# A decoder's feed-forward hands normed and turned tokens, and split weights, to the attention behind it

## The chip, the core and the metric

One core of one Trainium2 chip runs the whole program in one launch. The metric is device time in microseconds; the kernel before and the kernel after are both judged by the median of their runs. The profile is one execution taken by the hardware profiler. Engines are TensorE (PE, with PEld for its weight loads), VectorE (DVE), ScalarE (ACT), GpSimd (POOL) and SyncE (SP), which issues the DMAs.

## What is computed

Two decoder layers over 2048 tokens of 512 features, all in fp32: each layer is an attention, a cross attention and a feed-forward, each behind a layer norm and added to `x`.

```python
x = x + L0_attn(norm(x), ...)            # "gqa" block
x = x + L0_xattn(norm(x), ctx, ...)      # "xat" block
x = x + L0_ffn(norm(x), c1, c2, w1, w2t) # "ffn" block
x = x + L1_attn(norm(x), Wqkv, Wo)       # "two" block, first half (ALiBi, causal)
x = x + L1_xattn(norm(x), ctx, ...)      # "two" block, second half
x = x + L1_ffn(norm(x), ...)             # "two" block, experts
```

The feed-forward that the change touches is sparse: `inter = xf @ c1.T @ c2.T` picks by argmax one of each 32 of 1792 hidden columns, and only the picked columns of `relu(w1 x)` reach `w2`:

```python
idx = argmax(inter.reshape(-1, 56, 32)) + arange(0, 1792, 32)
h   = relu(w1[idx] . xf);   out = sum_k h[k] * w2t[idx[k]]
```

## The kernel before

`X` stays on the chip for the whole program, 16 tiles of 128 tokens; four tiles are a group of 512 tokens. Each block of the program ends with a barrier of all engines. A product in fp32 is made of three products of a high and a low half: the high half is a rounded copy (ScalarE), the low half the rest (VectorE or GpSimd), hi·hi + hi·lo + lo·hi (`products`, L104).

**Layer norm** (`LayerNorm`). For a group: `vector_stat` per tile, `vector_var`, `scalar_sd`, `vector_xn` per tile (VectorE), then `tensor_turn` turns a tile on TensorE into a PSUM bank (L208), `scalar_hi` copies the high half `xnT_hi` (L220), `vector_lo` subtracts for `xnT_lo` (L226). The first group of a block goes tile by tile (`vector_first`, `scalar_first_sd`).

**Feed-forward** (`sparse_ffn`). A pass is one group, so there are four passes; the middle ones run in hardware loops. A pass has 16 units (`NU`): tile `t` = u // 4, quarter `q` = u % 4 of the hidden columns (448). Its head is `project_r`, twelve products with `c1` into bank H[0]; ScalarE's `keep_r` (L1250) and VectorE's `low_r` (L1326) make `rT`. Per unit:

- TensorE: `rank_product` into I[u % 2] (L1454), the `H` product of twelve (L104) into H[u % 2], two units later the turn of the kept columns into TP[u % 2] (L1486), four units later `second` (L1432), nine or twelve products into Y.
- VectorE: block maximum (L1358), equality (L1360), then behind GpSimd's ranking (L1303) a second maximum (L1368) and equality (L1370), and `h_kept` (L1379); later `hT_lo` (L1389) and, per tile, the sum to `X` (L1404; the last tile's L1332).
- ScalarE: `hT_hi` (L1281). It waits for the turn, and from the third unit on for `second` of two units earlier, which read the same buffer.

Each engine has its order written out by hand as a loop over s. At the end of a pass the next group is turned in banks I: tiles 0, 1 at s = 16 and tiles 2, 3 at s = 17, before `second` of units 12 and 13; tile t + 2 waits for `xnT_lo` of tile t, whose bank it takes. `project_r` of the next group stands between `second` of units 14 and 15, and the next pass begins with two rank products. The last pass turns nothing.

**Attention** (`small_attention`, block "two"). SP issues the weights `k`, `q`, `v`, `o`, two halves of a mask and of the ALiBi table. ScalarE makes their high halves (`weight_hi`, L579), GpSimd the low ones (`weight_lo`, L661; four pieces of `q`). TensorE turns the first group, makes `k`, `q0`, `q1` in banks G0, G1, G0; ScalarE keeps `k` in four masked copies `Kbd` (L525) and each query (L533). Then slots follow, a score pair each: scores (L1010), VectorE adds the table (L758) and takes maxima (L764), GpSimd shifts (L673), ScalarE exponentials (L550), VectorE sums (L783) and inverts, GpSimd normalises (L682), three slots later the turn (L1021) and `PT` (L556), then the values. Slots also hold the next group's work (`attention_plan`): in slot 0 `q2`, `q3`; in slot 1 `vt` and the turns of tiles 0 and 1; in slot 2 `vp` (its copy is `Vbd`, L544) and tiles 2 and 3; in slot 3 the next `k` and `q0`. ScalarE's order at the head of the block before:

```python
weight_hi(0, "q0"); keep((0, "x3"))
for name in ("q1", "q2", "q3", "v", "o"):
    weight_hi(0, name)
for item in order[ST:len(first)]:      # k, q0, q1
    keep(item)
```

Of the kernel before, what the change touches and what calls it, by code (L numbers as in the profile page):

```python
# [25 lines left out]
P = 128  # L26
D = 512
# [30 lines left out]
class Signals:  # L58
# [7 lines left out]
    def get(self, name, per, passes):  # L66
        sig = Sig(self.sems[name], self.total[name], per)
        self.total[name] += per * passes
        return sig


class Memory:
# [14 lines left out]
    def sig(self, name, per=1, passes=NST):  # L87
        return self.signals.get(name, per, passes)
# [25 lines left out]
class LayerNorm:  # L114
# [5 lines left out]
    def __init__(self, mem, X, ident, eps, wrap=0, width=STOK, xn=None, by_tile=False, groups=NST):  # L120
# [8 lines left out]
        self.hi = mem.sb("xnT_hi", [P, KC, width + wrap], F32R)  # L129
        self.lo = mem.sb("xnT_lo", [P, KC, width + wrap], F32R)  # L130
        passes = groups - 1 if by_tile else groups
        self.stat = mem.sig("ln_stat", ST + ST + 1, passes)
        self.sd_ready = mem.sig("ln_sd_ready", 1, passes)
        if by_tile:
            self.stat.base -= self.stat.per
            self.sd_ready.base -= self.sd_ready.per
            self.first_stat = mem.sig("ln_first_stat", len(self.FIRST), 1)
            self.first_sd = mem.sig("ln_first_sd", ST, 1)
        self.xn_ready = mem.sig("xn_ready", ST, groups)
        self.turned = mem.sig("xn_turned", ST, groups)  # L140
        self.hi_ready = mem.sig("xnT_hi_ready", ST + (1 if wrap else 0), groups)
        self.lo_ready = mem.sig("xnT_lo_ready", ST + (1 if wrap else 0), groups)
# [99 lines left out]
def small_attention(nc, signals, kinds, X, consts, drams, prefix, early=None, out=None):  # L242
# [14 lines left out]
    with ExitStack() as ctx:  # L257
        mem = Memory(ctx, nc, prefix, signals)
        parts = 1 if sign else 2
        Wq = [mem.sb(f"Wq{n}", [P, KC, D], F32R) for n in range(parts)]  # L260
        Wk = [mem.sb(f"Wk{n}", [P, KC, P], F32R) for n in range(parts)]
        Wv = [mem.sb(f"Wv{n}", [P, KC, P], F32R) for n in range(parts)]
        Wo = [mem.sb(f"Wo{n}", [P, KC, D], F32R) for n in range(parts)]
        rk = mem.sb("k_raw", [P, KC, P])
        rq = mem.sb("q_raw", [P, KC, D])
        rv = mem.sb("v_raw", [P, KC, P])
        ro = mem.sb("o_raw", [P, KC, D])
        ln = LayerNorm(mem, X, ident, eps, by_tile=True, groups=NX)
# [15 lines left out]
        oh = mem.sb("oT_hi", [P, 2, KC, P], F32R)  # L284
# [25 lines left out]
        w_landed = [mem.sig(f"weight_landed_{n}", 16, 1 if sign else 3) for n in range(4)]  # L310
        w_hi = mem.sig("weights_hi", 4 if sign else 24, 1)
        w_lo = mem.sig("weights_lo", 0 if sign else 22, 1)
# [67 lines left out]
        first = ["x0", "x1", "x2", "x3", "k", "q0", "q1"]  # L380
# [73 lines left out]
        def _(eng):  # L454
# [8 lines left out]
            for n in range(3):  # L463
                load_weight(0, n)
            if sign:
                load_x(eng, X, drams[0]["x"], 1, 2).then_inc(x_second.sem, 16)
# [39 lines left out]
        def _(eng):  # L506
# [87 lines left out]
            ln.scalar_first_sd(eng, 0)  # L594
            ln.scalar_first_sd(eng, 1)
            keep((0, "x0"))
            ln.scalar_first_sd(eng, 2)
            keep((0, "x1"))
            ln.scalar_first_sd(eng, 3)
            weight_hi(0, "k")  # L600
            keep((0, "x2"))
            if sign:
# [20 lines left out]
            for s in range(SLOTS):  # L623
# [33 lines left out]
        def _(eng):  # L657
# [81 lines left out]
        def _(eng):  # L739
# [106 lines left out]
            ln.vector_first(eng, [bank_of[0, f"x{t}"] for t in range(ST)])  # L846
            if sign:
                weight_sum(0, sum_k)
# [230 lines left out]

def attention_plan(groups, experts):  # L1080
# [61 lines left out]
def sparse_ffn(nc, signals, X, consts, a):  # L1142
# [5 lines left out]
    with ExitStack() as ctx:  # L1148
        mem = Memory(ctx, nc, "ffn", signals)
        W1 = [mem.sb(f"w1_{n}", [P, KC, INTER], F32R) for n in range(2)]  # L1150
# [3 lines left out]
        room = mem.sb("weights_raw", [P, ROOMS, 2 * D])  # L1154
        rank = mem.sb("block_rank", [P, BLK])
        ln = LayerNorm(mem, X, consts["ident"], consts["eps"], by_tile=True)
# [43 lines left out]
        w_hi = mem.sig("weights_hi", len(pieces), 1)  # L1200

# [1647 lines left out]
```

## Time and profile before

| | us |
|---|---|
| median of 3 runs | 2316.43 (2316.27 to 2316.84) |
| profiled execution | 2314.49 |
| its span, first to last instruction | 2312.7 |
| TensorE busy | 2214.8 (96%) |
| VectorE busy | 1375.7 (59%) |
| ScalarE busy | 1016.1 (44%) |
| GpSimd busy | 884.9 (38%) |
| mean granted TensorE clock | 0.99 |

Times in a profile's rows count from the first instruction. A matmul's end is modelled and overlaps the next one's start, so the distance from start to start is what products cost in a stream. In a row of the timeline the bracket at the end is the engine's idle time before the row and what ended it; `x4` is the number of instructions merged into the row. 1.00 of the granted clock is 2.4 GHz, 0.50 is 1.2 GHz.

### The profile page before, as it was taken

How to read it: one execution, taken by the hardware profiler on the slowest of the kernel's cores; microseconds unless marked ns; L12 is line 12 of the kernel's file. 1: busy time of each engine (PE TensorE's matmuls, PEld its weight loads, DVE VectorE, ACT ScalarE, POOL GpSimd, SP SyncE). 2: the span in 40 equal slices, each digit the busy share in tenths (PEclk: the TensorE clock that was granted, in tenths of full speed). 3: DMA queues.
4: the chain of work that ended last, by engine and by line, in shares of the span. 5: the costliest groups of instructions: out<-in, count | busy, mean ns of one | idle time of the engine just before them, and what ended most of it. 6: DMA issues, size and time to landing. Idle time of an engine off the chain costs nothing. (4 is left out here: it accounts for less than half of the span.)

```text
span 2312.7 us, 39447 instructions
## 1 busy us (share of the span) xinstructions
PE 2214.8 (96%) x15918; PEld 1745.8 (75%) x15918; DVE 1375.7 (59%) x2389; ACT 1016.1 (44%) x1737; POOL 884.9 (38%) x654
## 2 busy tenths in 40 slices
PE   7997999999999999999999989999998999999998
PEld 4675877778787777877778768888886677777776
DVE  6887533344333543333433378687685888888866
ACT  6774543445445454443544432111113656566532
POOL 2675231332314323132331335111123668777621
PEclk9999999999999999999999989999999999999999
DMA  4000111110112101111001021000004000100001
GB/s 161 2 20 20 55 38 37 37 56 19 37 37 73 56 19 37 37 37 55 22 35 33 24 94 55 1 0 0 0 1 119 2 1 15 48 26 10 1 1 73
DMA packets 23032, 80.65 MB, mean 35 GB/s; under 512 B 4048, under 2 KB 6224, under 8 KB 16720
## 3 DMA queue, kind: packets, MB, share of 16 engines
q1 hardware_dynamic: 22864, 78.28, 9.9%
q8 instruction: 121, 1.98, 0.3%
q14 instruction: 47, 0.39, 0.1%
HBM read 74.08 MB, written 4.19 MB: 34 GB/s over the span
## 5 line engine op out<-in xcount | busy, mean ns | idle before, releaser
L2478 PE MATMUL xat_TP<-xat_Wo,xat_oT_hi 128*128 128x512 f32 x1024 | 322.5, 396 | 5.8 <-issue 5.8
L2176 POOL TENSOR_TENSOR xat_T<-xat_T,xat_mask 128x512 f32<-128x512 f32 x64 | 82.0, 1303 | 525.9 <-DVE xat_T L2258 525.9
L104 PE MATMUL xat_G<-xat_xnT_hi,xat_Wq 128*128 128x512 f32 x768 | 249.3, 397 | 0.0
L2478 PEld LDWEIGHTS xat_TP<-xat_Wo,xat_oT_hi 128*128 128x128 f32 x1024 | 187.3, 188 | 58.1 <-issue 22.4
L2285 DVE TENSOR_TENSOR X<-X,xat_TP 128x512 f32<-128x512 f32 x128 | 87.0, 680 | 202.4 <-PE xat_TP L2478 202.4
L2249 DVE RECIPROCAL xat_q_inv_rms<-xat_OT 128x16 f32<-128x16 f32 x32 | 8.3, 258 | 328.9 <-PE xat_OT L2405 328.9
L2478 PE MATMUL xat_TP<-xat_Wo,xat_oT_lo 128*128 128x512 f32 x512 | 199.5, 390 | 0.0
L1303 POOL TENSOR_TENSOR ffn_one_hot<-ffn_one_hot,ffn_block_rank 128x448 f32<-128x448 f32 x64 | 75.4, 1179 | 267.2 <-DVE ffn_one_hot L1360 267.1
L673 POOL TENSOR_TENSOR two_T<-two_T,two_row_max 128x512 f32<-128x512 f32 x128 | 131.4, 1048 | 110.9 <-DVE two_row_max L764 110.6
L104 PEld LDWEIGHTS xat_G<-xat_xnT_hi,xat_Wq 128*128 128x128 f32 x768 | 144.3, 188 | 34.1
L1281 ACT ACTIVATE ffn_hT_hi<-ffn_TP 128x384 fp32r<-128x384 f32 x64 | 34.8, 544 | 303.1 <-PE ffn_Y L1432 260.5
L104 PE MATMUL ffn_H<-ffn_w,ffn_xnT_hi 128*128 128x448 f32 x512 | 148.4, 371 | 6.6 <-DVE ffn_h_kept L1379 6.6
L104 PE MATMUL xat_G<-xat_xnT_lo,xat_Wq 128*128 128x512 f32 x384 | 151.8, 395 | 0.0
L1432 PE MATMUL ffn_Y<-ffn_w,ffn_hT_hi 128*128 128x512 f32 x448 | 145.4, 405 | 0.0
L682 POOL TENSOR_TENSOR two_T<-two_T,two_row_inv 128x512 f32<-128x512 f32 x128 | 133.2, 1062 | 15.3 <-DVE two_row_inv L788 14.9
L2163 POOL TENSOR_TENSOR xat_Wq<-xat_weights_raw,xat_Wq 128x2048 fp32r<-128x2048 f32 x16 | 74.0, 4624 | 153.0 <-ACT xat_Wq L2042 153.0
L556 ACT ACTIVATE two_PT<-two_TP 128x512 f32<-128x512 f32 x128 | 76.3, 596 | 94.0 <-PE two_TP L1021 93.8
L2478 PEld LDWEIGHTS xat_TP<-xat_Wo,xat_oT_lo 128*128 128x128 f32 x512 | 96.1, 188 | 20.7
L104 PEld LDWEIGHTS ffn_H<-ffn_w,ffn_xnT_hi 128*128 128x128 f32 x512 | 97.4, 192 | 18.5 <-DVE ffn_h_kept L1379 9.2
L2182 POOL TENSOR_TENSOR xat_T<-xat_T,xat_row_inv 128x512 f32<-128x512 f32 x64 | 66.1, 1044 | 104.9 <-DVE xat_row_inv L2272 104.9
L2109 ACT ACTIVATE xat_qT<-xat_G 128x512 f32<-128x512 f32 x96 | 57.1, 595 | 98.1 <-PE xat_G L104 98.1
L104 PE MATMUL ffn_H<-ffn_w,ffn_xnT_lo 128*128 128x448 f32 x256 | 94.9, 371 | 0.0
(436 smaller groups left out, 5630.6 us busy)
## 6 DMA issues: line engine op xcount, KB each, us to landing
xat_weights_raw<-in_Cq_q SPq DMA_DIRECT2D x16, 1024.0 KB, 4.9
xat_weights_raw<-in_Cq_o SPq DMA_DIRECT2D x16, 1024.0 KB, 4.8
xat_kv_raw<-in_Cq_kv SPq DMA_DIRECT2D x7, 1024.0 KB, 7.3
two_ctxT_raw<-in_ctxT SPq DMA_DIRECT2D x8, 512.0 KB, 3.8
ffn_weights_raw<-in_w1T SPq DMA_DIRECT2D x8, 448.0 KB, 3.7
ffn_weights_raw<-in_w SPq DMA_DIRECT2D x7, 512.0 KB, 3.6
out<-X SPq DMA_DIRECT2D x6, 512.0 KB, 3.1
X<-in_x SPq DMA_DIRECT2D x2, 1024.0 KB, 6.9
```

What stands on the lines that cost most here:

```text
L104: last = eng.matmul(out, a, b, start=(n == 0), stop=(n == len(steps) - 1))
L556: eng.activation(PT[:, u % PTS, :, :, :], TP[:, :].rearrange("p (c g n) -> p c g n", c=2, g=2), ACT.Copy)\
L673: eng.tensor_tensor(row, row, mx[:, u % 4, :].unsqueeze(2).to_broadcast([P, CH, SEQ]), ALU.subtract)\
L682: eng.tensor_tensor(row, row, ri[:, s % 2, r, :].unsqueeze(2).to_broadcast([P, CH, SEQ]), ALU.mult)\
L1303: eng.tensor_tensor(e, e, rank[:, :].unsqueeze(1).to_broadcast([P, QB, BLK]), ALU.mult)\
L1432: last = eng.matmul(Y[t % 2][:, :], lhs, rhs, start=(m == 0 and lhs is h and rhs is w), stop=(m == CHUNKS - 1 and lhs is l))
L2109: eng.activation(qT[:, h, :], Q[h][:, :], ACT.Copy).then_inc(q_ready.sem, 1)
L2163: return eng.tensor_tensor(w[1][:, :, :], landed[:, :, :], w[0][:, :, :].bitcast(F32), ALU.subtract)
L2176: eng.tensor_tensor(T[:, n, :, :], T[:, n, :, :], mask[:, :].unsqueeze(1).to_broadcast([P, ROWS, SEQ]), ALU.add)\
L2182: eng.tensor_tensor(T[:, n, :, :], T[:, n, :, :], ri[:, n, :].unsqueeze(2).to_broadcast([P, ROWS, SEQ]), ALU.mult)\
L2285: eng.tensor_tensor(xt, xt, TP[m % 2][:, :], ALU.add).then_inc(y_added.sem, 1)
L2478: last = eng.matmul(TP[m % 2][:, :], x, w, start=(n == 0), stop=(n == len(steps) - 1))
```

## The change

The feed-forward's last pass now also does the layer norm and the turns of the next block's first group (group 4 of the feed-forward's count is `X`'s group 0 again), and the attention's `k`, `q` and `v` weights are loaded and split in the feed-forward. `xn`, `xnT`, the raw room, the buffer of `W1`'s high half (where the split weights come to lie) and an output buffer are shared by both blocks. In every pass the turns move one unit later, ScalarE's copies of the turned tiles move behind the loop over units, VectorE's low halves follow in two pairs, and the first rank product of the next pass is issued inside `second` of the last unit. In the attention `Wo` is split in slots 1 (high) and 2 (low), the ALiBi table is loaded first, and the tile-by-tile norm falls away.

```diff
@@ small_attention
-        first = ["x0", "x1", "x2", "x3", "k", "q0", "q1"]
+        first = (["x0", "x1", "x2", "x3"] if sign else []) + ["k", "q0", "q1"]
...
             else:
-                load_weight(0, 3)
                 for half in range(2):
-                    eng.dma_start(mraw[half * SEQ:(half + 1) * SEQ, :], drams[1]["mask"]).then_inc(small.sem, 16)
                     eng.dma_start(table[half * SEQ:(half + 1) * SEQ, :, :, :, :], drams[0]["alibi"])\
                        .then_inc(small.sem, 16)
+                    eng.dma_start(mraw[half * SEQ:(half + 1) * SEQ, :], drams[1]["mask"]).then_inc(small.sem, 16)
+                load_weight(0, 3)
                 load_context(NST, 0)
...
-                weight_hi(0, "q0")
-                keep((0, "x3"))
-                for name in ("q1", "q2", "q3", "v", "o"):
-                    weight_hi(0, name)
-            for item in order[ST:len(first)]:
-                keep(item)
-                if pair and item[1] == "k":
-                    ln.scalar_sd(eng, 1)
+                ln.scalar_sd(eng, 1)
+            for item in first:
+                if item[0] != "x":
+                    keep((0, item))
...
+                if pair and s == 1:
+                    weight_hi(0, "o")
...
-                for name in ("k", "q0", "q1", "q2", "q3", "v", "o"):
-                    weight_lo(0, name)
...
+                    if s == 2:
+                        weight_lo(0, "o")
@@ sparse_ffn, sync
+            for r in range(ROOMS):
+                eng.wait_ge(split_lo[r].sem, split_lo[r].at(0, uses[r]))
+            for n, name in enumerate("kqv"):
+                eng.dma_start(lead["r" + name][:, :, :], nexts[name]).then_inc(next_landed[n].sem, 16)
@@ sparse_ffn, scalar
+            def next_high(name):
+                src, w, n = next_piece(name)
+                eng.wait_ge(next_landed[n].sem, next_landed[n].at(0, 16))
+                eng.wait_ge(h_done.sem, h_done.at(NST - 1, NU))
+                eng.activation(w[0], src, ACT.Copy).then_inc(next_hi.sem, 1)
...
-                    if more and s >= NU:
-                        for t in (2 * (s - NU), 2 * (s - NU) + 1):
-                            ln.scalar_hi(eng, i + 1, t, I[t % 2])
+                for t in range(ST):
+                    ln.scalar_hi(eng, i + 1, t, I[t % 2])
+                    if not more:
+                        next_high(LEAD[t])          # LEAD = k, q0, q1, q2, q3, v
                 if more:
                     keep_r(i + 1)
+                else:
+                    for name in LEAD[ST:]:
+                        next_high(name)
@@ sparse_ffn, gpsimd
+            for n, name in enumerate(LEAD):
+                src, w, _ = next_piece(name)
+                eng.wait_ge(next_hi.sem, next_hi.at(0, n + 1))
+                eng.tensor_tensor(w[1], src, w[0].bitcast(F32), ALU.subtract).then_inc(next_lo.sem, 1)
@@ sparse_ffn, vector
-                    if more and s > NU:
-                        for t in (2 * (s - NU - 1), 2 * (s - NU - 1) + 1):
-                            ln.vector_lo(eng, i + 1, t, I[t % 2])
+                    if s == NU + 2:
+                        ln.vector_lo(eng, i + 1, 0, I[0])
+                        ln.vector_lo(eng, i + 1, 1, I[1])
...
+                ln.vector_lo(eng, i + 1, 2, I[0])
+                ln.vector_lo(eng, i + 1, 3, I[1])
                 if more:
                     low_r(i + 1)
@@ sparse_ffn, tensor
+                if inside is not None and j == 2:      # in second()
+                    inside()
...
-                    if more and s in (NU, NU + 1):
-                        if s == NU:
+                    if s in (NU + 1, NU + 2):
+                        if s == NU + 1:
                             eng.wait_ge(eq_ready.sem, eq_ready.at(i, NU))
-                        for t in (2 * (s - NU), 2 * (s - NU) + 1):
+                        for t in (2 * (s - NU - 1), 2 * (s - NU - 1) + 1):
                             x_turn(i + 1, t)
+                    if more and s == NU + 3:
+                        eng.wait_ge(h_ready.sem, h_ready.at(i, NU))
+                        project_r(i + 1)
                     u = s - 4
                     if 0 <= u < NU:
-                        second(eng, i, u)
-                    if more and s == NU + 2:
-                        eng.wait_ge(h_ready.sem, h_ready.at(i, NU))
-                        project_r(i + 1)
+                        second(eng, i, u, (lambda: first_rank(i + 1)) if more and u == NU - 1 else None)
```

The statistics and norms (`vector_stat`, `vector_var`, `vector_xn`, `scalar_sd`), before under `if more`, now run in the last pass too.

## Rows read from the trace of the kernel before

**Rows 1.** Busy time by stage: one pass (us; PE, PEld, DVE, ACT, POOL, granted clock).

```profile
1575.40:1671.10 95.70, 92.85 (x460) 79.60 (x459) 74.29 (x119) 11.46 (x22) 18.41 (x16) 1.00 0.00 0
```

**Rows 2.** Timeline of the feed-forward's end and the next head (start, us, engine).

```profile
1760.26 0.40 PE L1432 MATMUL ffn_Y<-ffn_w,ffn_hT_lo 128*128 128x512 f32 x1
...
1760.69 0.69 DVE L1332 TENSOR_TENSOR X<-X,ffn_Y 128x512 f32<-128x512 f32 x1 [3.52 <-PE ffn_Y L1432]
...
1764.08 1.02 PE L208 MATMUL two_G<-ident,two_xn 128*128 128x128 f32 x4 [3.43 <-DVE two_xn L155]
...
1771.47 0.76 PE L104 MATMUL two_G<-two_xnT_hi,two_Wk 128*128 128x512 f32 x1 [1.46 <-DVE two_xnT_lo L226]
...
1775.31 1.91 ACT L579 ACTIVATE two_Wo<-two_o_raw 128x2048 fp32r<-128x2048 f32 x1 [2.59 <-DMA two_o_raw<-in_L1o]
...
1777.13 2.40 ACT L525 ACTIVATE two_Kbd<-two_G,headmask 128x512 f32<-128x512 f32 x4
...
1779.58 0.51 PE L104 MATMUL two_G<-two_xnT_hi,two_Wq 128*128 128x512 f32 x1 [0.93 <-ACT two_Kbd L525]
...
1783.34 1.09 PE L1010 MATMUL two_S<-two_Kbd,two_qT 64*64 64x256 f32 x16 [0.69 <-ACT two_qT L533]
```

**Rows 3.** The chain that ended last, window 1640 to 1800.

```profile
1762.97 12.32 DMA two_o_raw<-in_L1o
```

**Rows 4.** Busy time by stage, within the head.

```profile
1767.50:1771.00 3.50, 2.23 (x8) 1.43 (x8) 2.32 (x6) 2.55 (x5) 2.38 (x2) 0.50 1.06 352
```

**Rows 5.** Timeline of a turn between passes, and of the last pass's tail.

```profile
1659.09 1.25 PE L208 MATMUL ffn_I<-ident,ffn_xn 128*128 128x128 f32 x8 [1.49 <-DVE ffn_xnT_lo L226]
...
1663.73 1.08 ACT L220 ACTIVATE ffn_xnT_hi<-ffn_I 128x512 fp32r<-128x512 f32 x2
...
1664.36 1.29 DVE L226 TENSOR_TENSOR ffn_xnT_lo<-ffn_I,ffn_xnT_hi 128x512 fp32r<-128x512 f32 x2 [4.34 <-ACT ffn_xnT_hi L220]
...
1665.70 0.50 PE L104 MATMUL ffn_H<-ffn_xnT_hi,ffn_c 128*128 128x512 f32 x1 [0.46 <-DVE ffn_xnT_lo L226]
...
1668.57 0.63 PE L1432 MATMUL ffn_Y<-ffn_w,ffn_hT_hi 128*128 128x512 f32 x2
...
1669.40 0.69 DVE L1326 TENSOR_TENSOR ffn_rT<-ffn_H,ffn_rT 64x512 fp32r<-64x512 f32 x1 [3.15 <-ACT ffn_rT L1250]
...
1671.77 0.62 DVE L1358 TENSOR_REDUCE ffn_block_max<-ffn_I 128x14 f32<-128x448 f32 x1 [1.68 <-PE ffn_I L1454]
...
1681.02 0.68 PE L104 MATMUL ffn_H<-ffn_w,ffn_xnT_hi 128*128 128x448 f32 x2 [0.86 <-DVE ffn_h_kept L1379]
...
1755.36 0.39 PE L1432 MATMUL ffn_Y<-ffn_w,ffn_hT_lo 128*128 128x512 f32 x1
...
1755.85 0.60 ACT L1281 ACTIVATE ffn_hT_hi<-ffn_TP 128x512 fp32r<-128x512 f32 x1 [2.74 <-PE ffn_Y L1432]
```

**Rows 6.** Timeline of an earlier block's start, from attention to cross attention.

```profile
219.60 1.26 POOL L700 TENSOR_TENSOR X<-X,gqa_v_raw 128x512 f32<-128x512 f32 x1 [3.10 <-DVE gqa_v_raw L825]
...
221.47 1.20 PE L104 MATMUL xat_S<-xat_Wkv,xat_ctxT_hi 128*128 128x512 f32 x2 [2.67 <-PEq L257]
```

**Rows 7.** Timeline of the head: GpSimd's low halves of four columns.

```profile
1769.92 5.08 POOL L661 TENSOR_TENSOR two_Wq<-two_q_raw,two_Wq 128x512 fp32r<-128x512 f32 x4 [0.56 <-ACT two_Wq L579]
```

**Rows 8.** Timeline of slots 1 to 4.

```profile
1798.50 1.19 ACT L544 ACTIVATE two_Vbd<-two_G 64x512 f32<-64x512 f32 x2 [0.48 <-PE two_G L981]
...
1802.74 0.47 PE L104 MATMUL two_G<-two_xnT_hi,two_Wk 128*128 128x512 f32 x1 [0.88 <-DVE two_xnT_lo L226]
...
1812.51 2.04 POOL L673 TENSOR_TENSOR two_T<-two_T,two_row_max 128x512 f32<-128x512 f32 x2 [3.95 <-DVE two_row_max L764]
```

**Rows 9.** Timeline of two of TensorE's waits, and busy time behind the first.

```profile
1395.01 0.67 PE L104 MATMUL ffn_H<-ffn_w,ffn_xnT_hi 128*128 128x448 f32 x2 [1.78 <-DVE ffn_h_kept L1379]
...
1842.70 0.72 PE L104 MATMUL two_G<-two_Wo,two_oT_hi 128*128 128x512 f32 x2 [1.74 <-DVE two_xnT_lo L226]
...
1395.60:1399.00 3.40, 3.40 (x11) 3.05 (x10) 3.20 (x6) 1.02 (x1) 3.40 (x2) 0.50 0.46 131
```

More of the change, by code:

```diff
@@ L64, in __init__, with get @@
         self.total = {name: 1 for name in names}
-    def get(self, name, per, passes):
-        sig = Sig(self.sems[name], self.total[name], per)
-        self.total[name] += per * passes
+    def get(self, name, per, passes, had=0):
+        sig = Sig(self.sems[name], self.total[name] - had, per)
+        self.total[name] += per * passes - had
         return sig
@@ L85, in ps2, with sig @@
         return self.ctx.enter_context(self.nc.psum_tensor(f"{self.prefix}_{name}", [P, 1024], F32))
-    def sig(self, name, per=1, passes=NST):
-        return self.signals.get(name, per, passes)
+    def sig(self, name, per=1, passes=NST, had=0):
+        return self.signals.get(name, per, passes, had)
 def products(eng, out, pairs):
@@ L128, in __init__ @@
         self.xn = mem.sb("xn", [P, ST, D]) if xn is None else xn
[L129 to L133, printed above, removed]
+        if kept is None:
+            self.hi = mem.sb("xnT_hi", [P, KC, width + wrap], F32R)
+            self.lo = mem.sb("xnT_lo", [P, KC, width + wrap], F32R)
+        else:
+            self.hi, self.lo = kept
+        first = by_tile or had
+        self.stat = mem.sig("ln_stat", ST + ST + 1, groups, ST + ST + 1 if first else 0)
+        self.sd_ready = mem.sig("ln_sd_ready", 1, groups, 1 if first else 0)
         if by_tile:
-            self.stat.base -= self.stat.per
-            self.sd_ready.base -= self.sd_ready.per
             self.first_stat = mem.sig("ln_first_stat", len(self.FIRST), 1)
             self.first_sd = mem.sig("ln_first_sd", ST, 1)
[L139 to L142, printed above, removed]
+        n = ST + (1 if wrap else 0)
+        self.xn_ready = mem.sig("xn_ready", ST, groups, ST if had else 0)
+        self.turned = mem.sig("xn_turned", ST, groups, ST if had else 0)
+        self.hi_ready = mem.sig("xnT_hi_ready", n, groups, n if had else 0)
+        self.lo_ready = mem.sig("xnT_lo_ready", n, groups, n if had else 0)
     def vector_first(self, eng, banks):
@@ L461, in load_context @@
                    .then_inc(ctx_landed.sem, 16)
-            for n in range(3):
-                load_weight(0, n)
             if sign:
+                for n in range(3):
+                    load_weight(0, n)
                 load_x(eng, X, drams[0]["x"], 1, 2).then_inc(x_second.sem, 16)
@@ L593, in _ @@
                 eng.activation(unused[:, :], eps[:, :], ACT.Sqrt)
[L594 to L602, printed above, removed]
+                ln.scalar_first_sd(eng, 0)
+                ln.scalar_first_sd(eng, 1)
+                keep((0, "x0"))
+                ln.scalar_first_sd(eng, 2)
+                keep((0, "x1"))
+                ln.scalar_first_sd(eng, 3)
+                weight_hi(0, "k")
+                keep((0, "x2"))
                 weight_abs(0)
@@ L1393, in vector_pass @@
                             low(eng, n)
-                    if more and 0 <= s - NORM < ST:
+                    if 0 <= s - NORM < ST:
                         ln.vector_stat(eng, i + 1, s - NORM)
@@ L1397, in vector_pass @@
                             ln.vector_var(eng, i + 1)
-                    if more and 0 <= s - NORM - ST < ST:
+                    if 0 <= s - NORM - ST < ST:
                         ln.vector_xn(eng, i + 1, s - NORM - ST)
@@ L1413, in _, with second @@
             vector_pass(NST - 1, False, True, NST - 2)
-        def second(eng, i, u):
+        def second(eng, i, u, inside=None):
             t, q = divmod(u, NQ)
@@ L2806, in decoder, with shared, view @@
             cross_attention(nc, signals, X, consts, a, early)
[L2807 to L2814 removed]
+        with ExitStack() as kept:
+            def shared(name, shape, dt=F32):
+                return kept.enter_context(nc.sbuf_tensor(f"shared_{name}", shape, dt))
+            lead = {"xn": shared("xn", [P, ST, D]), "xnT": [shared(f"xnT_{n}", [P, KC, STOK], F32R) for n in ("hi", "lo")],
+                    "room": shared("weights_raw", [P, 6 * D]), "pool": shared("weights", [P, KC * INTER], F32R)}
+            at = [0]
+            def view(name, size, dt=None):
+                x = lead[name][:, at[0]:at[0] + KC * size]
+                at[0] += KC * size
+                return (x if dt is None else x.bitcast(dt)).rearrange("p (k n) -> p k n", k=KC)
+            for name, size in (("rk", P), ("rq", D), ("rv", P)):
+                lead[name] = view("room", size)
+            at[0] = 0
+            for name, size in (("Wq", D), ("Wk", P), ("Wv", P)):
+                lead[name] = [view("pool", size) for n in range(2)]
+            lead["oh"] = lead["pool"][:, at[0]:at[0] + 2 * KC * P].rearrange("p (t k n) -> p t k n", t=2, k=KC)
+            sparse_ffn(nc, signals, X, consts, a, lead, {name: a["L1" + name] for name in "kqv"})
+            small_attention(nc, signals, ("alibi", "cross"), X, consts,
+                            [{"q": a["L1q"], "k": a["L1k"], "v": a["L1v"], "o": a["L1o"], "alibi": a["alibi"]},
+                             {"q": a["Xq"], "k": a["Xk"], "v": a["Xv"], "o": a["Xo"],
+                              "ctxT": a["ctxT"], "mask": a["mask_SxS2_bk0"]},
+                             {"q": a["moe_W"], "k": a["moe_A"], "v": a["moe_gate"], "o": a["moe_B"], "b1": a["L1_ffn_gb1"],
+                              "gamma": a["L1_ffn_ln_gamma"], "beta": a["L1_ffn_ln_beta"], "b2": a["L1_ffn_gb2"],
+                              "w2": a["moe_gw2"], "rank": a["expert_rank"]}], "two", out=out, lead=lead)
```

67 lines of the change are left out of this document (38 added, 29 removed).

## The prediction

> **What bounds the kernel now.** I read the busy times by stage first, then the feed-forward's end and the head of the next block in order of time, the chain that ends last there, and one turn from pass to pass. The stage table [rows 1] shows TensorE busy 92.85 of a pass's 95.70 us, VectorE 74.29, ScalarE and GpSimd under 20: inside a pass TensorE sets the time, and only its waits are to be had. They lie at the edges. At the head [rows 2] the last `ffn_Y` product ends at 1760.66, `X` is added until 1761.38, and TensorE waits 3.43 us for the first normed tile; at 1779.58 the second query product starts, 18.9 us after the last `ffn_Y`, at 1783.34 the first scores. The chain [rows 3] runs through the landing of `o_raw` (12.32 us), ScalarE's copy of `Wo` and the four `Kbd` copies queued behind it; so the `k` product ahead of it, most of it at a granted clock of 0.50 (1.2 GHz) [rows 4], is not even last. At a turn from pass to pass [rows 5] TensorE waits 1.49 us for `xnT_lo` of tile 0 and 0.46 for that of tile 3, and when the next pass has begun 0.86 us for `h_kept`: VectorE's chain of max, equal, max, equal, keep is the slower one until `second` joins TensorE's work. There are three such turns (1.49 stands at all three).
>
> **The head, without the work that moves.** What is left between the last product and `q1` is the last add (0.03 and 0.69 us [rows 2]), the block's end, the `k` products and `Kbd`. From the end of the last work to TensorE's first product, with everything ready, another block's start shows 0.61 us (219.60 + 1.26 to 221.47) [rows 6]. Twelve products to their last end take 3.1 (1779.58 to 1783.34, less 0.65 for the query's copy), at full clock, since TensorE now idles only 0.72 + 0.61 = 1.3 us. `Kbd` with the start of the product behind it is 1777.13 to 1779.58, 2.45. The second group's statistics on VectorE and `sd` run beside the `k` products. Sum 0.72 + 0.61 + 3.1 + 2.45 = 6.9 where 18.9 stood: **-12.0**.
>
> **The last pass, which takes that work in.** Sixteen transposes: eight take 1.25 us with their drain [rows 5], about 0.95 in a stream, so 1.9. The order within the tail decides the rest. ScalarE now copies `xnT_hi` of tile 0 only after `hT_hi` of unit 15, and that one waits until `second` of unit 13 has left its buffer. The turn of tile 2 stands right behind that same `second` and needs its bank read. So behind the last product come 0.10 (1755.36 + 0.39 to 1755.85), 0.49 to the next copy (two in 1.08), 0.63 to `xnT_lo`, 0.65 for it and some 0.1 to TensorE [rows 5]: a wait of **2.0 us**, where 1.49 stood at the turns and none in this pass. Tile 1's copy has a weight split (a quarter of `Wo`'s 1.91, 0.5) ahead of it on ScalarE, so the turn of tile 3 waits another 0.5; draining and refilling at both waits about 0.4. Together **+4.8**. The norms and statistics run where the other passes carry the same work without a wait. GpSimd's six low halves take 5.08 / 4 = 1.27 each [rows 7], 7.6 us; they can begin at 1758.4 (1755.85 + 0.9, then 0.49 and two copies) and end at 1766.1, the last add at 1761.38 + 4.8 = 1766.2. That is a tie: no cost, and about 1 us if they run late. The three weight loads sit on SP behind the last room's, with nothing behind them in the block.
>
> **The head's new order on the other queues.** The high half of `Wo` (1.91 us) moves to the end of slot 1 on ScalarE. Behind it are the second exponentials, `Vbd` and the copies of tiles 2 and 3. VectorE, which reads the exponentials, is busy with its maxima until then; but `Vbd` (1798.50 before) slips 1.4, with it the bank for tile 3, and TensorE's `k` product of the next group, which already waits 0.88 at 1802.74 [rows 8], starts about **0.5** later. GpSimd's low half of `Wo` (four columns of 1.27, 5 us at most) goes behind the second normalisations. There 3.95 us idle stand before the shift at 1812.51 [rows 8]; the shift ahead of that one slips by nearly 4, to about when its exponentials were taken before. Nothing; 3 to 4 us if that cover went. The alibi table now goes first on SP, `o_raw` behind it, and the next layer's three weights follow at once. VectorE wants the table at about 1777, 1.2 behind the first scores; even `o_raw`'s 12.32 from an issue at 1769 gives 1781, and TensorE needs slot 0's result only in its fourth slot. Nothing.
>
> **The three turns.** TensorE, to the first `H` product: 1.49 becomes 2.0; the 0.46 before `project_r` goes, since tile 3's low half is done beside `second` of unit 14; but the first rank product now sits in the middle of the last `second`. Six of its twelve products take 1.4 (half of 1668.57 to 1671.77, less 0.4 for the rank product), and `rT`'s low half is ready 1.5 after its first product (1669.40 + 0.69 against 1668.57) [rows 5]: a new wait of about 0.3. With drains the first `H` product is 0.4 later. VectorE: its first maximum comes 1.2 earlier, but the second rank product still stands behind the whole `second`, 0.4 later than before, and its maximum, before at 1672.97 (1671.77 + 1.20), can start at 1672.35: the chain is **0.6** ahead from there on. The wait of 0.86 needs a relative gain of 0.86, and 0.6 + 0.4 is more; so it goes, and in the unit behind it the chain leads again: -0.6 each, **-1.8** for three. Bounds: +0.4 each if the chain gains nothing, -0.9 if the second rank product is no brake.
>
> **The clock at the four new waits.** Of the waits that began at full clock, seven from 1.49 to 1.74 us were followed by full clock (two products in 0.72 at 1842.70), five from 1.78 to 2.67 by half (two in 1.20 at 221.47) [rows 5, 6, 9]. Behind the 1.78 TensorE ran 3.4 us at 0.50: 1.7 us lost, and at a turn nothing hides that, since `second`, `project_r` and the rank product follow in series. A wait of 2.0 is nearer to the second kind; but five cases are few, and dense products stand on both sides here. I take two of the four: **+3.4**; bounds 0 and +6.8.
> The Trainium skill (TensorE: Matmul & The Clock Gate, section "HAM oscillation — how this bites in real kernels") lets the clock fall only behind gaps longer than any of these four; by it the sum would be -8.5 instead of -5.1. This trace speaks against it: the wait of 1.78 was followed by 0.50.
>
> **Sum.** -12.0 + 4.8 + 0.5 - 1.8 + 3.4 = -5.1. The profiled execution is 2314.49 (span 2312.7 and 1.8 around it), so 2309.4; the runs' median lies 1.94 above it, and the forecast is 2316.43 - 5.1 = **2311.3**.
>
> **Rivals.**
> A, no wait costs clock: -8.5, 2307.9. For it: dense work close on both sides. Against: all five waits over 1.74.
> B, all four fall: -1.7, 2314.7. For it the same five; against it, that between 1.74 and 1.78 the edge can hardly be the length alone.
> C, slower: each fall lasts twice as long, 3.4 us lost at each of the four waits: -8.5 + 13.6 = +5.1, 2321.5. For it: at the head the clock was low for more than 6.8 us (four transposes in 1.02 at 1764.08, a product in 0.76 at 1771.47, against 0.50 at 1665.70) [rows 2, 5]. Against: there TensorE went on waiting, here it has `second` behind the turns. It decides from 2.1 us lost per wait on.
> D, the head does not start at once, as GpSimd's halves or the table come later than worked out: 1 to 3 us, so about -3, 2313.4. For it the tie of 0.1 us; against it the slots of slack above.
>
> **Chances.** One to three falls 0.58 (three of them, -3.4, 0.17), A 0.15, B 0.17, C 0.05, D 0.05. What a measurement of this kernel can tell from no change is about 0.2%, 4.6 us: faster (below 2311.8) are A and one or two falls, 0.15 + 0.41 = 0.56; the same are three falls, B and most of D, 0.38; slower C and a little of D, 0.06. Range: from A's time and a little for turns without the brake, 2307.5, to B's and half a microsecond, 2315.2.
>
> **What would show it.** Right: in the last pass two turns of tiles with a wait near 2.0 for `xnT_lo` before the second, `second` of the last unit 4.8 later; `k` products within 0.7 us of the last add, at full clock; `q1` directly behind `Kbd`; first scores 7 us earlier against the last pass's start; at the three turns a wait of 2.0, a short one before the rank product, and no 0.86. Wrong: a pass that still waits 0.86 or more in its first units; a turn whose wait is 1.5 or less; `k` products at 0.50; VectorE waiting for the table; TensorE waiting in slots 2 to 5 where it did not. The forecast falls if none of the four waits shows half clock behind it, or all do.

## The result and the profile after

| kernel | median of 5 runs, us | range |
|---|---|---|
| before | 2316.43 | 2314.86 to 2316.84 |
| after | 2307.07 | 2305.56 to 2308.51 |

The ratio is 0.996 (95% interval 0.9946 to 0.9975): 9.4 us faster, with 5.8 to 12.5 inside the interval. 5.1 were forecast. The profiled execution is 2308.27 (span 2306.5), so trace against trace the gain is only 6.2. Part of the rest lies ahead of the work that the change touches: the feed-forward's first turned tile starts at 1361.33 before and at 1362.28 after.

The waits came where and as long as they were worked out. The timeline of the changed kernel at a turn and at the last pass's tail, which answers to [rows 5]:

```profile
1470.74 0.60 ACT L1307 ACTIVATE ffn_hT_hi<-ffn_TP 128x512 fp32r<-128x512 f32 x1 [3.62 <-PE ffn_Y L1470]
1471.23 1.08 ACT L222 ACTIVATE shared_xnT_hi<-ffn_I 128x512 fp32r<-128x512 f32 x2
...
1471.86 1.29 DVE L228 TENSOR_TENSOR shared_xnT_lo<-ffn_I,shared_xnT_hi 128x512 fp32r<-128x512 f32 x2 [4.15 <-ACT shared_xnT_hi L222]
...
1472.68 1.25 PE L210 MATMUL ffn_I<-ident,shared_xn 128*128 128x128 f32 x8 [2.04 <-DVE shared_xnT_lo L228]
...
1759.54 0.66 PE L210 MATMUL ffn_I<-ident,shared_xn 128*128 128x128 f32 x4 [1.96 <-DVE shared_xnT_lo L228]
1760.54 0.66 PE L210 MATMUL ffn_I<-ident,shared_xn 128*128 128x128 f32 x4 [0.35 <-DVE shared_xnT_lo L228]
```

TensorE waits 2.04 at the turn and 1.96 in the last pass, where 2.0 was forecast, then 0.35 (forecast 0.5). ScalarE's first row is the reason: the high copy of the last unit waits 3.62 us for a product to free its buffer, and the two copies of `xnT_hi` stand behind it.

The clock did not follow the forecast. These are the stretches of 3.4 us behind the four new waits, then behind one that was there before (start and end, length, busy time of PE, PEld, DVE, ACT and POOL, granted clock):

```profile
1472.68:1476.08 3.40, 3.40 (x18) 2.79 (x19) 2.35 (x4) 1.19 (x2) 0.00 (x0) 1.00 0.00 0
1568.20:1571.60 3.40, 3.40 (x18) 2.79 (x19) 2.36 (x4) 1.20 (x2) 0.00 (x0) 1.00 0.00 0
1663.73:1667.13 3.40, 3.40 (x18) 2.79 (x19) 2.35 (x4) 1.20 (x2) 0.00 (x0) 1.00 0.00 0
1759.54:1762.94 3.40, 3.05 (x17) 2.45 (x18) 2.58 (x4) 3.40 (x8) 3.40 (x3) 1.00 0.00 0
...
1836.11:1839.51 3.40, 3.40 (x10) 2.69 (x11) 2.93 (x5) 0.00 (x0) 1.16 (x2) 0.63 0.00 0
```

None of the four is followed by half clock. The last row is behind the wait of 1.74 for `xnT_lo` which in the kernel before had full clock behind it [rows 9], as it has in a second trace of the changed kernel (again, below); here the clock falls. So the same wait, of the same length between the same products, falls in one execution and not in another.

The end of the feed-forward and the head, which answer to [rows 2], and slot 1, which answers to [rows 8]:

```profile
1759.35 7.50 POOL L1352 TENSOR_TENSOR shared_weights<-shared_weights_raw,shared_weights 128x512 fp32r<-128x512 f32 x6 [15.26 <-ACT shared_weights L1276]
...
1766.14 0.69 DVE L1366 TENSOR_TENSOR X<-X,ffn_Y 128x512 f32<-128x512 f32 x1 [3.58 <-PE ffn_Y L1470]
...
1767.51 0.48 PE L104 MATMUL two_G<-shared_xnT_hi,shared_weights 128*128 128x512 f32 x1 [1.41 <-PEq L1156]
...
1770.53 2.43 ACT L533 ACTIVATE two_Kbd<-two_G,headmask 128x512 f32<-128x512 f32 x4
...
1772.82 0.69 PE L104 MATMUL two_G<-shared_xnT_hi,shared_weights 128*128 128x512 f32 x2
...
1776.71 1.09 PE L1015 MATMUL two_S<-two_Kbd,two_qT 64*64 64x256 f32 x16 [0.69 <-ACT two_qT L541]
...
1794.20 0.66 PE L210 MATMUL two_G<-ident,shared_xn 128*128 128x128 f32 x4 [1.92 <-ACT two_Vbd L552]
...
1796.32 0.47 PE L104 MATMUL two_G<-shared_xnT_hi,shared_weights 128*128 128x512 f32 x1
```

GpSimd's six low halves end at 1766.85, the last add at 1766.83: the tie of the forecast. The `k` products start 0.68 behind it at full clock, and the row at 1772.82, which holds the last product of the first query quarter and the first of the second, shows no wait beyond `Kbd` (to 1772.96). Counted from the last pass's last rank product (1739.20 before, 1740.09 after), the first scores come at 36.62 instead of 44.14.

### The profile page after: what moved, and what is told of

Same layout as the page of the kernel before. It is cut to its first block and busy times, and to the rows that moved or that the text cites. A ratio compares the mean times of both kernels' runs of the same rounds, so it can differ in the third digit from the quotient of the medians.

```text
span 2306.5 us, 39454 instructions
## 1 busy us (share of the span) xinstructions
PE 2210.8 (96%) x15918; PEld 1744.0 (76%) x15918; DVE 1377.8 (60%) x2387; ACT 1017.5 (44%) x1734; POOL 885.5 (38%) x654
## 5 line engine op out<-in xcount | busy, mean ns | idle before, releaser
L104 PE MATMUL two_G<-shared_xnT_hi,shared_weights 128*128 128x512 f32 (+1 forms) x344 | 118.1, 406 | 1.5 <-PEq L1156 1.4
L104 PE MATMUL ffn_H<-shared_weights,shared_xnT_hi 128*128 128x448 f32 x256 | 95.2, 372 | 5.0 <-DVE ffn_h_kept L1413 4.8
L104 PE MATMUL ffn_H<-shared_weights,shared_xnT_lo 128*128 128x448 f32 x256 | 94.2, 368 | 0.0
```

Of the source, the lines that this page charges most:

```text
L104: last = eng.matmul(out, a, b, start=(n == 0), stop=(n == len(steps) - 1))
```

## The experiments

All ratios are to the kernel before, in runs on the same chip. Half clock behind a wait is called a fall. The first question is whether a wait of 2 us at these places has no price in clock (theory 1 of again) or whether falls there are a matter of chance. In each expectation "theory 1" is that run's own.

**again**, the changed kernel unchanged.

> The changed kernel itself, once more, for a second trace of its four new waits. Theory 1 (a wait of about 2 us at these four places does not lower the clock at all): 2305.5 to 2308.5 us, three waits of 2.04 and one of 1.96 again, and full clock behind all four. Rival 2 (whether the clock falls there is a matter of chance, the forecast's two in four, and the first trace happened to show none): at least one stretch of half clock directly behind one of the four, 1.7 us for each, and times spread to match. Besides: in the first trace the first `project_r` came 2.4 us later after the start of the feed-forward than before, with VectorE's normalising at 1.57 and 2.09 us beside GpSimd; if that is a matter of chance it is not there in every trace, if it comes from the change it is.

2306.66 us, 0.9966 (0.9953 to 0.9979): -7.9. Four waits of 2.04, 2.04, 2.04 and 1.96, no fall behind any. The first rank product stands 17.42 us behind the start of the feed-forward, as before (17.38), where the first trace had 19.82: that delay is not the change's.

**head_only**: the last pass of after, the turns of before. TensorE's part of the edit is shown; ScalarE's copies, VectorE's low halves, `project_r` and the first rank product go back to their old places with it.

```diff
-                    if s in (NU + 1, NU + 2):
+                    at = NU if more else NU + 1
+                    if s in (at, at + 1):
...
```

> The changed kernel with the turns of passes 0 to 2 in the order of before and the first rank product at the start of its pass; only the last pass prepares the attention's head. Theory 1: the head is nearly all of it: its windows give -7.1 (last H product to first scores) and the removed half clock is in that, so about -8.2 against before, 2308; three waits of 1.49 at the turns as before. Rival (the turns, with their new order, carry a large share of the 9.4 us): -6.5 or less, 2310 and more.

2310.97 us, 0.9976 (0.9965 to 0.9987): -5.6, where I expected -8.2. Two things stand in its trace. A pass takes 96.45 and 96.41 us where before has 95.93 and 95.94, with the same order of instructions: something else had changed, which the runs on the tiles' place below settle. And the wait of 1.96 in the last pass is followed by a fall (the stretch behind it):

```profile
1756.60:1760.00 3.40, 3.14 (x12) 2.52 (x13) 2.50 (x4) 3.10 (x7) 3.40 (x3) 0.56 0.00 0
```

**turns_only**: the new turns on the kernel before.

```diff
-                    if more and s in (NU, NU + 1):
-                        if s == NU:
+                    if more and s in (NU + 1, NU + 2):
+                        if s == NU + 1:
...
-                        second(eng, i, u)
+                        second(eng, i, u, (lambda: first_rank(i + 1)) if more and u == NU - 1 else None)
```

> The kernel before with only the turns of passes 0 to 2 in the new order and the first rank product inside the last unit; the last pass and the attention's head as before. Theory 1: three times the 0.41 us by which the periods of the passes differ: -1.2, 2315.2, three waits of 2.04 at full clock. The forecast's own terms without the clock: -1.8, 2314.6; with falls behind one or two of the three waits: -0.1 to +1.6, 2316 to 2318.

2315.14 us, 0.9999 (0.9991 to 1.0008). The periods of the passes are 95.13, 95.18 and 96.85 instead of 95.93, 95.94 and 96.23: the turn itself is worth -0.8, and the third one a fall, behind one of three equal waits (the stretches behind the second and the third):

```profile
1562.57:1565.97 3.40, 3.40 (x18) 2.78 (x19) 2.35 (x4) 1.20 (x2) 0.00 (x0) 1.00 0.00 0
1657.74:1661.14 3.40, 3.40 (x13) 3.01 (x14) 2.45 (x4) 1.20 (x2) 0.00 (x0) 0.52 0.00 0
```

That fall costs 96.85 - 95.18, less the 0.3 by which the third period is longer anyway: 1.4 us. So theory 1 of again does not hold: the price is not nothing, it is rare. The median alone does not show the gain of the turns: three of -0.8 with one fall are -1.0, which lies inside the interval (-2.1 to +1.9), and so does no change.

**wait_1** and **wait_2** make the four waits longer, by one and by two more copies on ScalarE ahead of `hT_hi` of the last unit.

```diff
+                    if u == NU - 1:
+                        for j in range(1):      # 2 in wait_2
+                            eng.activation(hh[:, u % 2, 0:n], TP[u % 2][:, 0:n], ACT.Copy).then_inc(extra.sem, 1)
+                            eng.wait_ge(extra.sem, extra.at(i, j + 1))
```

> The changed kernel with ScalarE's high copy of the last unit's turned activations made twice, the second after the first, in each pass; the four new waits grow from 2.04 by some 0.75 us each. So far half clock came behind 3 of 20 waits of 1.96 to 2.04 at these places, at 1.3 to 1.45 us each, and behind every wait of 3.43 and 3.63. Theory 1 (the longer the wait, the oftener it holds what lowers the clock): about two of these four fall; 3 us for the copies and 3 for the falls, about 2313. Rival (only the place in time decides, not the length): none or one falls, 2310 to 2311.

> The same with three copies, waits of about 3.5 us. Theory 1: all four fall, 6 us for the copies and 5.6 for the falls: about 2318. Rival: none or one falls, 2313 to 2314.

wait_1: 2312.38 us, 0.9992 (0.9983 to 1.0001); waits of 2.66, 2.67, 2.67 and 2.59. wait_2: 2314.67 us, 1.0001 (0.9992 to 1.0011); waits of 3.30, 3.29, 3.30 and 3.22. The stretches behind the four waits of wait_1, then of wait_2:

```profile
1473.76:1477.16 3.40, 3.40 (x18) 2.78 (x19) 2.36 (x4) 1.20 (x2) 0.00 (x0) 1.00 0.00 0
1569.93:1573.33 3.40, 3.40 (x14) 2.71 (x15) 2.35 (x4) 1.19 (x2) 0.00 (x0) 0.70 0.00 0
1667.67:1671.07 3.40, 3.40 (x18) 2.78 (x19) 2.35 (x4) 1.20 (x2) 0.00 (x0) 1.00 0.00 0
1764.08:1767.48 3.40, 3.05 (x14) 2.38 (x15) 2.58 (x4) 3.40 (x8) 3.40 (x3) 0.76 0.00 0
```

```profile
1472.07:1475.47 3.40, 3.40 (x18) 2.78 (x19) 2.35 (x4) 1.19 (x2) 0.00 (x0) 1.00 0.00 0
1568.86:1572.26 3.40, 3.40 (x13) 2.84 (x14) 2.44 (x4) 1.19 (x2) 0.00 (x0) 0.57 0.00 0
1667.20:1670.60 3.40, 3.40 (x14) 2.74 (x15) 2.35 (x4) 1.19 (x2) 0.00 (x0) 0.67 0.00 0
1765.84:1769.24 3.40, 3.05 (x13) 2.42 (x14) 2.58 (x4) 3.40 (x8) 3.40 (x3) 0.72 0.00 0
```

Two of four fall at 2.6, three of four at 3.3. From the start of the feed-forward to the first scores the two take 422.20 and 426.15 us against 416.82 in after: 5.4 and 9.3 more, of which 2.5 and 5.0 are the longer waits themselves, so 1.4 a fall; the periods within each trace give 1.5 to 1.6 (97.73 against 96.17, 98.34 against 96.79).

Eight waits in two traces are few, but all 14 traces together agree that the length counts. Of TensorE's waits that began at full clock none of 170 from 1.0 to 1.72 us was followed by a fall, 2 of 18 from 1.73 to 1.77, 18 of 66 from 1.78 to 2.06, and all 18 of 3.43. Which of equal waits falls changes from run to run.

The length is not all. In an earlier block TensorE waits 2.10 us behind sparser work, with 0.80 idle just ahead, and there 12 of the 14 traces fall, against 3 of 20 waits of 1.96 to 2.04 between the dense products of the turns (after, the timeline, and in the second fence the stretch behind the wait):

```profile
202.05 0.63 PE L1026 MATMUL gqa_TP<-ident,gqa_T 128*128 128x128 f32 x4 [0.80 <-ACT gqa_PT L564]
204.78 0.64 PE L1042 MATMUL gqa_O<-gqa_PT,gqa_Vbd 128*32 128x128 f32 x16 [2.10 <-DVE gqa_oT_lo L801]
```

```profile
204.78:208.18 3.40, 3.40 (x25) 2.81 (x26) 1.23 (x2) 0.60 (x1) 3.40 (x4) 0.60 0.00 0
```

No run changes the work around a wait and leaves its length, so that part is not shown by an experiment.

**hi_first** takes the wait away instead of pricing it.

```diff
+                    if s == NU + 1:
+                        ln.scalar_hi(eng, i + 1, 0, I[0])
+                        ln.scalar_hi(eng, i + 1, 1, I[1])
                     eng.wait_ge(t_done.sem, t_done.at(i, u + 1))
...
                 for t in range(ST):
-                    ln.scalar_hi(eng, i + 1, t, I[t % 2])
+                    if t >= 2:
+                        ln.scalar_hi(eng, i + 1, t, I[t % 2])
```

> The changed kernel with ScalarE's high copies of the first two turned tiles issued ahead of the high copy of the last unit's turned activations, in all four passes. In the trace that last copy waits 3.62 us for the product two units back to free its buffer, and the high copies, the low halves and the turn of tiles 2 and 3 stand behind it in line. Theory 1 (the wait of 2.04 is this order in ScalarE's queue and nothing else): the wait goes in all four passes, -2.04 in each of three, and about -0.5 in the last, where GpSimd's six low halves end only 0.5 earlier and become the bound of the block's end: -6.6 against the changed kernel, about 2300.5. Rival (the wait moves on to the next product, which waits for the low halves of tiles 2 and 3): -3 or less, with a new wait at `project_r` or the last-but-one product.

2301.1 us, 0.9937 (0.9924 to 0.995): -6.7 against again's ratio, where -6.6 was expected. That the total fits is partly luck. No turn waits any more, and the periods go from 95.52 to 93.11, which is -2.4 each where -2.04 was expected. The last pass, expected at -0.5, loses 2.2 (38.78 us from the last rank product to the first scores, 36.62 in after): the block's end moved to GpSimd, as worked out, but I had not priced what follows (timeline, and in the second fence the stretch behind TensorE's row):

```profile
1752.53 7.50 POOL L1356 TENSOR_TENSOR shared_weights<-shared_weights_raw,shared_weights 128x512 fp32r<-128x512 f32 x6 [14.77 <-ACT shared_weights L1276]
...
1757.05 0.69 DVE L1370 TENSOR_TENSOR X<-X,ffn_Y 128x512 f32<-128x512 f32 x1 [1.85 <-PE ffn_Y L1474]
...
1760.65 0.77 PE L104 MATMUL two_G<-shared_xnT_hi,shared_weights 128*128 128x512 f32 x1 [3.63 <-PEq L1156]
```

```profile
1760.65:1767.25 6.60, 6.60 (x17) 5.22 (x18) 4.67 (x14) 1.41 (x3) 1.51 (x1) 0.55 0.88 184
```

The add ends at 1757.74, GpSimd at 1760.03; TensorE waits 3.63 and runs at half clock for most of the 6.6 us behind it.

**hi_first_split** issues the six high halves of the weights in the gap that ScalarE has there.

```diff
                         ln.scalar_hi(eng, i + 1, 1, I[1])
+                        if not more:
+                            for name in LEAD:
+                                next_high(name)
...
```

> As hi_first, with ScalarE's six high halves of the attention's weights issued right behind the first two high copies of the last pass, where ScalarE waits 2.2 us for the product two units back, so that GpSimd's six low halves start some 4 us earlier. In hi_first these ended 1760.03, 2.3 us behind the last addition (1757.74), held the block's end, made a wait of 3.63 there and half clock for 6.8 us behind it. Theory 1: the block ends with the last addition, the wait goes back to about 1.4, the clock stays full: -2.3 and -3.4 against hi_first's trace (2304.2), -2.4 and no fall against hi_first at its best; about 2298.5. Rival (the high halves now stand ahead of the last unit's high copy and hold up its product): a wait of 1 to 2 at the last product, and 2301 as hi_first.

2295.1 us (2291.88 to 2296.04), 0.9913 (0.9899 to 0.9926): by the ratios 20 us faster than before and 12 faster than after, the best of the study. GpSimd now ends 0.5 ahead of the last add (timeline, and the stretch behind TensorE's row):

```profile
1747.25 7.54 POOL L1353 TENSOR_TENSOR shared_weights<-shared_weights_raw,shared_weights 128x512 fp32r<-128x512 f32 x6 [11.96 <-ACT shared_weights L1276]
...
1754.58 0.69 DVE L1367 TENSOR_TENSOR X<-X,ffn_Y 128x512 f32<-128x512 f32 x1 [2.40 <-PE ffn_Y L1471]
...
1755.85 0.47 PE L104 MATMUL two_G<-shared_xnT_hi,shared_weights 128*128 128x512 f32 x1 [1.30 <-PEq L1156]
```

```profile
1755.85:1759.25 3.40, 3.40 (x15) 2.81 (x16) 2.95 (x11) 0.66 (x2) 1.51 (x1) 1.00 0.75 162
```

**best** adds an earlier `Wo` to it.

```diff
+                if pair and s == 1:      # behind the exponentials, not at the slot's end
+                    weight_hi(0, "o")
...
```

> hi_first_split with ScalarE's high half of `Wo` issued behind the two exponentials of slot 1 and ahead of the copy of `vT`, where ScalarE waits 1.71 us for TensorE, instead of at the slot's end, where it stands ahead of `Vbd`. Theory 1: `Vbd` comes 1.9 earlier, the wait of 1.91 at the next group's turns shrinks to about 0.2, and of that 1 to 1.7 us reach the end, since the stretch up to the next `k` product is TensorE's: 2293.5 to 2294. Rival (the forecast's price of +0.2 to +0.5 for this piece was right, and the wait covers work of VectorE and GpSimd that is next in line): no more than 0.5, 2295.

2297.21 us, 0.9922 (0.9908 to 0.9935), no better. The wait of 1.91 for `Vbd` shrinks to 0.71, and `k` of the next group now waits 0.88 for `xnT_lo`, as it did before the change [rows 8]:

```profile
1783.60 0.66 PE L210 MATMUL two_G<-ident,shared_xn 128*128 128x128 f32 x4 [0.71 <-ACT two_Vbd L552]
...
1786.60 0.47 PE L104 MATMUL two_G<-shared_xnT_hi,shared_weights 128*128 128x512 f32 x1 [0.88 <-DVE shared_xnT_lo L228]
```

From the first scores to that product: 19.31 us here, 19.61 after, 19.40 before. So `Wo` in slot 1 costs 0.2 to 0.3, and the wait that one sees there mostly stands in place of another. The rival was right.

**The tiles' place.** before_moved gives the kernel before the addresses of after, before_w1 moves its weights alone; pad320 and xnT_back move the tiles of after.

```diff
# before_moved
+        xn = mem.sb("xn", [P, ST, D])
+        xnT = [mem.sb(f"xnT_{n}", [P, KC, STOK], F32R) for n in ("hi", "lo")]
+        room = mem.sb("weights_raw", [P, ROOMS, 2 * D])
         W1 = [mem.sb(f"w1_{n}", [P, KC, INTER], F32R) for n in range(2)]
...
# before_w1
-        W1 = [mem.sb(f"w1_{n}", [P, KC, INTER], F32R) for n in range(2)]
         W2 = [mem.sb(f"w2_{n}", [P, CHUNKS, D], F32R) for n in range(2)]
...
         room = mem.sb("weights_raw", [P, ROOMS, 2 * D])
+        W1 = [mem.sb(f"w1_{n}", [P, KC, INTER], F32R) for n in range(2)]
# pad320
+            shared("pad", [P, 80])
             lead = {"xn": shared("xn", [P, ST, D]), ...
# xnT_back
+            lead = {"pool": shared("weights", ...), "room": shared("weights_raw", ...), "xn": ..., "xnT": ...}
```

> The kernel before, with the feed-forward's tiles declared in another order, so that its normalised rows, their turned halves and both halves of `w1` lie at the addresses that they have in the changed kernel; no instruction and no order is changed. In the traces each product with `w1` takes 363 ns in the kernel before and in turns_only, and 367 ns in the changed kernel and in all of its variants so far. Theory 1 (it is the place of the tiles): 367 ns here too, the period of a pass 96.4 instead of 95.93, +0.5 in each of four passes, +2 in all, 2318. Rival (it comes with the change in another way, through the tiles that both stages share or through the signals): 363 ns, 95.93 and no change, 2316.

> The kernel before with `w1` declared behind the other weights, so that only the weights change their addresses and the turned halves stay where they were. before_moved showed that the place of the tiles costs 4 ns a product. If the place of the turned halves (TensorE's stationary side) decides: 363 ns and a period of 95.93, as before. If that of the weights, or the distance between the two, does: 367 ns and 96.43.

> The changed kernel with 320 unused bytes ahead of the tiles that both stages share, so that these, `w1` and `w2` begin at a multiple of 512 bytes in each partition, as the turned halves did in the kernel before and none of them does in the changed kernel. If the beginning within 512 bytes is what makes a product with `w1` take 367 ns: 363 ns, 0.5 less a pass, 2305 instead of 2307. Rival (the distance between the tiles or their order decides): 367 ns still and 2307.

> The changed kernel with the shared tiles in another order: weights first, then the landing room, then the normalised rows and their turned halves, all of them beginning where they did within 512 bytes. If the distance or the order decides: the products with `w1` go to another duration than 367 ns, 363 at best, and the period of a pass to 95.0; if only the beginning within 512 bytes does: 367 ns and 95.55.

before_moved: 2318.11 us, 1.0011 (1.0001 to 1.002), periods of 96.43. before_w1: 2313.92 (one run), 95.94 and 95.93. The products with `w1` and the high half, by shape (count, busy us, mean ns), in before_moved, then in before_w1, in a stretch inside a pass:

```profile
L104 PE MATMUL ffn_H<-ffn_w,ffn_xnT_hi 128*128 128x448 f32 x58 | 16.6, 367 | 0.0
```

```profile
L104 PE MATMUL ffn_H<-ffn_w,ffn_xnT_hi 128*128 128x448 f32 x58 | 16.4, 363 | 0.0
```

pad320: 2306.36 us, 0.9961 (0.9946 to 0.9977), 366 to 367 ns, periods of 95.50; xnT_back: 2306.64 (one run), 367 to 368 ns, periods of 95.62 and 95.53. The products read only the weights and the turned halves, and the weights' place changes nothing. So by elimination it is the place of the turned halves, TensorE's stationary side, that costs 4 ns a product and 0.5 us a pass. Neither a beginning at 512 bytes nor the order among the shared tiles brings it back. No run moves the turned halves alone, and what about the place does it stays open.

## Why the prediction was wrong, step by step

**The step that failed: "The clock at the four new waits".** "A wait of 2.0 is nearer to the second kind; but five cases are few ... I take two of the four: +3.4." In the two traces of the changed kernel none of eight falls; the forecast had named this as what would fell it. Over all kernels that have these waits at 1.96 to 2.04 it is 3 of 20: after 0 of 4, again 0 of 4, pad320 0 of 4, xnT_back 1 of 4, turns_only 1 of 3, head_only 1 of 1. At 1.3 to 1.5 us each (96.85 against 95.48 in turns_only; last rank product to first scores 37.86 in head_only and 38.05 in xnT_back against 36.6) four waits cost some 0.8 us on the mean, where 3.4 stood. The price of one, 1.7, was nearly right; the share, two of four, was not. The forecast read an edge between 1.74 and 1.78 out of single sightings, and both sides of it gave way: 1.74 fell in the trace after, 2.04 mostly did not. Its rival A was what came. Its reason, dense work close on both sides, does not keep the clock up by itself, as the falls in turns_only, head_only and xnT_back have the same work on both sides; but the 12 of 14 falls behind the sparser work of the earlier block speak for it as one cause beside the length. What the runs show is a share that grows with the length: 3 of 20 at 2.0, 2 of 4 at 2.6, 3 of 4 at 3.3. How much the work around it takes off stays open.

By the Trainium skill (TensorE: Matmul & The Clock Gate, section "HAM oscillation — how this bites in real kernels") no wait of this length is enough. At the four new waits the traces of the changed kernel agree; 0.52 behind a wait of 2.04 in turns_only does not. The same page (section "What's actually happening") says that what the clock gate looks at runs freely and is not set anew by the kernel; that agrees with equal waits that fall in one run and not in the next.

**Head and last pass, -12.0 + 4.8 = -7.2.** Measured 44.14 to 36.62 and 36.56: -7.5. Right in both parts (from the last rank product to the last `ffn_Y` product +4.6, from there to the first scores -12.1), with the tie at GpSimd, 0.68 to the first `k` product and 0.35 for the second wait.

**The three turns, -1.8.** Measured -0.41, -0.41 and -0.35. The turn itself does more than forecast (-0.8 in turns_only, 96.43 to 95.53 in after against head_only), but each pass also pays 0.5 for the tiles' place. The forecast put a wait of 0.86 at every turn, read from the last one; before has 0.67, 0.67 and 0.86 there, and 0.22, 0.22 and 0.32 one unit later. After the change the first of these is gone, 0.07, 0.11 and 0.32 are left one unit later, and the new gap before the rank product is 0.1, not 0.3. The waits of a turn add up to 2.83 before and 2.33 in turns_only, which is 0.5 of the 0.8; the other 0.3 stands in no wait of TensorE.

**That 0.5 in each of four passes, +2, was in no step.** The change lets both blocks share tiles, and these are declared first; the forecast costed instructions and waits, and took products that the diff doesn't touch to stay as they were.

**`Vbd` and `Wo`, +0.5.** Measured +0.2, and best takes 0.3 of it back without a gain in time that can be seen. The queues on SP and the alibi table cost nothing, as forecast: VectorE adds the table right behind the first scores.

Without the clock term the forecast's sum was -8.5, 2307.9; the medians gave -9.4 and, with again's ratio, -7.9. The measured terms, -7.5, -1.2 and +0.2, and 0.5 for the place in the first pass, which stands in none of them, make -8.0. That this is close to -8.5 is partly luck: the larger gain of the turns and the price of the place, both missed, nearly cancel.

## What to carry to other kernels

A wait for an engine with an order of its own is first read there: what stands ahead of the work that is waited for, and what does that wait for? Two copies moved ahead of one that waits 3.62 us brought 6 to 7 us here, and a queue filled in the same gap another 5 to 6, more together than the change itself. A fall of the clock behind a wait is priced by a share counted over several traces, not by single waits of one. And a change that declares tiles in another order is compared by the durations of instructions that it doesn't touch.

## What the runs showed of the hardware

**Normalising beside GpSimd.** In the feed-forward's first microseconds the traces are of two kinds: the first rank product 17.4 us behind the start (before, again, xnT_back) or 19.8 (all others, kernels with the order of before among them). The rows are VectorE's normalising of the last tile and GpSimd's split of a weight in after, then VectorE's in again:

```profile
1366.86 2.09 DVE L157 TENSOR_SCALAR shared_xn<-X,ffn_ln_mean_var,ffn_ln_rstd 128x512 f32<-128x512 f32 x1
...
1366.58 2.08 POOL L1222 TENSOR_TENSOR ffn_w<-shared_weights_raw,shared_weights 128x896 fp32r<-128x896 f32 x1 [0.71 <-ACT shared_weights L1266]
```

```profile
1364.70 0.66 DVE L157 TENSOR_SCALAR shared_xn<-X,ffn_ln_mean_var,ffn_ln_rstd 128x512 f32<-128x512 f32 x1
```

The same instruction takes 0.66 us, or 2.09 when GpSimd's split has begun 0.28 ahead of it, and then it ends 0.3 behind the split. By the Trainium skill (SBUF — State Buffer, section "SBUF: two separate sides") the two share a pair of ports that, in some of VectorE's instructions, whoever starts first holds to its end; these rows agree. Who comes first is decided by tenths of a microsecond: on the tile before, VectorE starts 0.14 ahead of GpSimd in again and takes 0.55, and 0.03 ahead in after and takes 1.57. It moves the first rank product by 2.4 us. Not all of that reaches the end: from the first turned tile to the last rank product after takes 377.81 and again 377.41, pad320 377.13 and xnT_back 375.08, so 0.4 to 2.1 is left; again falls behind a wait of 2.01 that the others do not have.

**The place of a stationary tile** is worth 1% of a product's time (363 against 367 ns), the same instructions in the same order, by the elimination above.

**Waits and the clock.** Below 1.73 us no wait of TensorE in these 14 traces was followed by half clock (none of 170 from 1.0 us on); from there to 2.06 us 20 of 84 were, and at 3.43 all 18. A fall behind one of the waits between dense products cost 1.3 to 1.6 us.
